# Experts' last layers: only the 192 unmasked outputs, high and low weights side by side in one 384-column moving operand

## What was changed

The weights of a last layer are kept as one tile `[128, 2, deep, 192]`, high and low beside each other. For every k, one product takes high activations against 384 columns (high and low weights), and one takes low activations against the 192 high columns and accumulates onto the low half of the bank. Each batch has its own bank (6 + b), in every last layer. VectorE adds both halves of each bank, so it does four additions of 192 columns in place of two of 256; the first 64 columns are copied once a turn. The cut of the weights on GpSimd leaves the 64 masked columns out and clears nothing.

```diff
+KEPT = C - MASKED
...
-        if n in LAST_LAYERS:
-
-            for k in range(0, CUT, C):
-                nc.gpsimd.memset(stage[p % 2][:, k:k + MASKED], 0.0).then_inc(s_hi.sem, 1)
-                s_hi.n += 1
-            pool.wait_ge(s_hi.sem, s_hi.n)
-        nc.gpsimd.tensor_copy(flat(hi[n])[:, c:c + CUT], stage[p % 2][:, :]).then_inc(s_hi.sem, 1)
+        nc.gpsimd.tensor_copy(spot(hi, p), raw(p)).then_inc(s_hi.sem, 1)
...
+        w_last = {n: sb(n, [128, 2, WIDE[n][0], KEPT], F32R) for n in LAST_LAYERS}
...
-        s_down, s_sum = sig("expert_out", 4), sig("expert_added", 4)
+        s_down, s_main, s_sum = sig("expert_out", 4 * B), sig("expert_main_added", 4 * B), sig("expert_added", 4 * B)
...
                     if func == "out":
                         downs += 1
-                        if downs > 2:
-                            pe.wait_ge(s_sum.sem, s_sum.at(t, downs - 2))
-                        else:
-                            pe.wait_ge(s_sum.sem, s_sum.at(t, downs + 2, back=1))
                         for b in range(B):
+                            if downs > 1:
+                                pe.wait_ge(s_sum.sem, s_sum.at(t, B * (downs - 2) + b + 1))
+                            else:
+                                pe.wait_ge(s_sum.sem, s_sum.at(t, B * 3 + b + 1, back=1))
                             tok = slice(ETT * b, ETT * b + ETT)
-                            last = three_passes(ps[:, 6 + downs % 2, C * b:C * b + C],
-                                                lambda k: hi[src][:, k, tok], lambda k: lo[src][:, k, tok],
-                                                lambda k: wh[:, k, :], lambda k: wl[:, k, :], ins,
-                                                ahead=(lambda: pe.wait_ge(s_lo.sem, s_lo.at(t, cut_no[written[src][1]] + 1)))
-                                                if b == 0 else None)
-                        last.then_inc(s_down.sem, s_down.up())
+                            for k in range(ins):
+                                if b == 0 and k == 2:
+                                    pe.wait_ge(s_lo.sem, s_lo.at(t, cut_no[written[src][1]] + 1))
+                                mm(ps[:, 6 + b, 0:2 * KEPT].rearrange("p (a c) -> p a c", a=2), hi[src][:, k, tok],
+                                   w_last[name][:, :, k, :], start=(k == 0), stop=False, skip_group_check=True)
+                                last = mm(ps[:, 6 + b, KEPT:2 * KEPT], lo[src][:, k, tok], wh[:, k, :],
+                                          start=False, stop=(k == ins - 1), skip_group_check=True)
+                            last.then_inc(s_down.sem, s_down.up())
...
-                    dve.wait_ge(s_down.sem, s_down.at(t, downs))
+                    if downs == 1:
+                        ve.tensor_copy(acc[:, :, 0:MASKED], total[:, :, 0:MASKED])
                     for b in range(B):
-                        last = ve.scalar_tensor_tensor(acc[:, b, :], ps[:, 6 + downs % 2, C * b:C * b + C],
-                                                       wt[:, b, e:e + 1], total[:, b, :], ALU.mult, ALU.add)
-                    last.then_inc(s_sum.sem, s_sum.up())
+                        dve.wait_ge(s_down.sem, s_down.at(t, B * (downs - 1) + b + 1))
+                        ve.scalar_tensor_tensor(acc[:, b, MASKED:C], ps[:, 6 + b, 0:KEPT], wt[:, b, e:e + 1],
+                                                total[:, b, MASKED:C], ALU.mult, ALU.add).then_inc(s_main.sem, s_main.up())
+                    for b in range(B):
+                        dve.wait_ge(s_main.sem, s_main.at(t, B * (downs - 1) + b + 1))
+                        ve.scalar_tensor_tensor(acc[:, b, MASKED:C], ps[:, 6 + b, KEPT:2 * KEPT], wt[:, b, e:e + 1],
+                                                acc[:, b, MASKED:C], ALU.mult, ALU.add).then_inc(s_sum.sem, s_sum.up())
                     dve.wait_ge(s_sum.sem, s_sum.at(t))
```

More of the change, by code:

```diff
@@ L1502, in cut_weights, with spot, raw @@
     end = len(pieces) if end is None else end
+    def spot(tiles, p):
+        n, c = pieces[p]
+        if n in LAST_LAYERS:
+            return tiles[n][:, c // C:(c + CUT) // C, :]
+        return flat(tiles[n])[:, c:c + CUT]
+    def raw(p):
+        if pieces[p][0] in LAST_LAYERS:
+            return stage[p % 2][:, :].rearrange("p (k c) -> p k c", c=C)[:, :, MASKED:C]
+        return stage[p % 2][:, :]
     def load(p):
@@ L1517, in cut_weights @@
         pool.wait_ge(s_raw[p % 2].sem, 16 * (p // 2 + 1))
-        if n in LAST_LAYERS:
-            for k in range(0, CUT, C):
-                nc.gpsimd.memset(stage[p % 2][:, k:k + MASKED], 0.0).then_inc(s_hi.sem, 1)
-                s_hi.n += 1
-            pool.wait_ge(s_hi.sem, s_hi.n)
-        nc.gpsimd.tensor_copy(flat(hi[n])[:, c:c + CUT], stage[p % 2][:, :]).then_inc(s_hi.sem, 1)
+        nc.gpsimd.tensor_copy(spot(hi, p), raw(p)).then_inc(s_hi.sem, 1)
         s_hi.n += 1
         pool.wait_ge(s_hi.sem, s_hi.n)
-        nc.gpsimd.tensor_tensor(flat(lo[n])[:, c:c + CUT], stage[p % 2][:, :], flat(hi[n])[:, c:c + CUT], ALU.subtract
-                                ).then_inc(s_lo.sem, 1)
+        nc.gpsimd.tensor_tensor(spot(lo, p), raw(p), spot(hi, p), ALU.subtract).then_inc(s_lo.sem, 1)
         if p + 1 == len(pieces) or pieces[p + 1][0] != n:
@@ L1576, in expert_phase @@
         v = lambda name, h: vec[:, VECS.index(name), h:h + 1]
-        w_hi, w_lo = (dict(keep["w_" + part], **{n: sb(f"{n}_{part}", [128, WIDE[n][0], 128 * WIDE[n][1]], F32R)
-                                                 for n in MIDDLE + LATE}) for part in ("hi", "lo"))
+        w_last = {n: sb(n, [128, 2, WIDE[n][0], KEPT], F32R) for n in LAST_LAYERS}
+        w_hi, w_lo = (dict(keep["w_" + part], **{n: w_last[n][:, i, :, :] if n in LAST_LAYERS else
+                                                 sb(f"{n}_{part}", [128, WIDE[n][0], 128 * WIDE[n][1]], F32R)
+                                                 for n in MIDDLE + LATE}) for i, part in enumerate(("hi", "lo")))
         DEEP = {"h0": 4, "h1": 4, "h2": 2}
@@ L1708, in logits, with three_passes @@
                 last.then_inc(s_gate.sem, 1)
-            def three_passes(out, a_hi, a_lo, b_hi, b_lo, ins, ahead=None):
+            def three_passes(out, a_hi, a_lo, b_hi, b_lo, ins):
                 products = [(a(k), b(k)) for k in range(ins) for a, b in ((a_hi, b_hi), (a_hi, b_lo), (a_lo, b_hi))]
                 for n, (a, b) in enumerate(products):
-                    if ahead and n == 6:
-                        ahead()
                     last = mm(out, a, b, start=(n == 0), stop=(n == len(products) - 1))
@@ L1803, in gated @@
             def gated(t):
-                act.wait_ge(s_sum.sem, s_sum.at(t, 4))
+                act.wait_ge(s_sum.sem, s_sum.at(t, 4 * B))
                 f(acc[:, :, :], acc[:, :, :], ACT.Silu).then_inc(s_gated.sem, 1)
@@ L1831, in turn @@
                 if more:
-                    act.wait_ge(s_sum.sem, s_sum.at(t, 1))
+                    act.wait_ge(s_sum.sem, s_sum.at(t, B))
                     act.sem_inc(s_passed, 1)
@@ L1852, in _ @@
         def _(dve):
-            for q in (by["V"], s_lo, s_sum, s_out, s_times_s):
+            for q in (by["V"], s_lo, s_main, s_sum, s_out, s_times_s):
                 q.open(dve)
@@ L2002, in turn @@
                     dve_step.whole()
-                for q in (by["V"], s_lo, s_sum, dve_step):
+                for q in (by["V"], s_lo, s_main, s_sum, dve_step):
                     q.restart()
```

## The computation

```python
o0 = _gelu(xf @ e0_up.T) @ e0_down.T
o1 = jax.nn.silu(xf @ e1_w1.T) * (xf @ e1_w2.T) @ e1_down.T
o2 = _gelu(_gelu(_gelu(xf @ e2_l1.T) @ e2_l2.T) @ e2_l3.T) @ e2_l4.T
o3 = _gelu(_gelu(xf @ e3_down.T) @ e3_up.T) @ e3_out.T
moe = wts[:, 0:1] * o0 + wts[:, 1:2] * o1 + wts[:, 2:3] * o2 + wts[:, 3:4] * o3
moe = moe.reshape(B, T, C).at[:, :, :M].set(0.0)   # M = 64, C = 256
return x + moe
```

## The kernel as it stood

| what | value |
|---|---|
| time, median of 3 runs | 2629.74 us (2621.84 to 2636.45) |
| span of the profiled execution | 2620.9 us |
| PE busy over the span | 2411.6 us (92%) |
| PE busy in 2100 to 2600 us | all of it, at granted clock 1.00 |
| DVE busy in 2100 to 2600 us | 56% to 62% |
| one turn of the expert phase | 42.8 us |

### Profiler output for the unedited kernel

One profiled execution on the slowest core, in us unless ns is written; L12 is line 12 of the kernel. 1 busy time (PEld: TensorE's weight loads), 2 busy tenths in 40 slices (PEclk: granted clock), 3 DMA queues, 4 the chain that ended last, 5 costly groups with the idle time before them and its releaser, 6 DMA issues. The chain is left out here.

```text
span 2620.9 us, 70945 instructions
## 1 busy us (share of the span) xinstructions
PE 2411.6 (92%) x28128; PEld 1743.3 (67%) x28128; DVE 1925.4 (73%) x3789; ACT 1276.5 (49%) x1940; POOL 189.2 (7%) x362
## 2 busy tenths in 40 slices
PE   5989889999888887699999999999999999999999
PEld 4777777777777776233333334333369999999999
DVE  6877777777777775598888888898746565656565
ACT  3333333333333331146676666676764545455454
POOL 0000000000000000302011011111350000000000
PEclk9999999999999999599999999999999999999999
DMA  2000011000000000212111121120220101010100
GB/s 79 14 23 22 23 26 27 23 22 22 22 23 22 23 18 19 54 44 78 33 51 45 34 55 37 35 62 6 70 77 26 38 22 40 21 40 20 40 22 27
DMA packets 144248, 90.48 MB, mean 35 GB/s; under 512 B 74688, under 2 KB 136768, under 8 KB 143872
## 3 DMA queue, kind: packets, MB, share of 16 engines
q1 hardware_dynamic: 141008, 79.92, 11.1%
q0 software_dynamic: 1840, 6.03, 0.7%
q10 hardware_dynamic: 1152, 0.79, 0.1%
HBM read 57.02 MB, written 29.36 MB: 33 GB/s over the span
## 5 line engine op out<-in xcount | busy, mean ns | idle before, releaser
L1412 DVE TENSOR_REDUCE a_mx<-ps 128x1 f32<-128x512 f32 (+3 forms) x1152 | 688.8, 655 | 111.5 <-PE ps L1245 56.4
L1388 ACT ACTIVATE a_pt<-ps 128x1024 f32<-128x1024 f32 (+3 forms) x640 | 540.0, 896 | 314.5 <-PE ps L1263 313.8
L1284 PE MATMUL ps<-a_pt,a_v_st 128*32 128x512 f32 (+3 forms) x2560 | 304.0, 547 | 1.1 <-POOL a_pt L1198 1.0
L1980 DVE TENSOR_TENSOR e_h_lo<-v_all,e_h_hi 128x512 fp32r<-128x512 f32 x208 | 151.0, 727 | 157.4 <-ACT e_h_hi L1830 154.5
L1263 PE MATMUL ps<-arena 64*128 64x512 bf16 (+7 forms) x1280 | 197.4, 353 | 19.6 <-ACT a_pt L1388 9.7
L1240 PE MATMUL ps<-arena 64*128 64x512 bf16 (+3 forms) x640 | 196.8, 364 | 18.8 <-DMA arena<-q_scratch 11.6
L1263 PE MATMUL ps<-a_qa,a_ka 64*128 64x512 bf16 (+7 forms) x1280 | 188.7, 352 | 15.2 <-ACT a_pt L1388 9.7
L1240 PE MATMUL ps<-a_ka,a_qa 64*128 64x512 bf16 (+3 forms) x640 | 186.9, 352 | 2.4 <-DVE a_mx L1412 1.1
L1828 ACT ACTIVATE v_all<-ps 128x512 f32<-128x512 f32 x176 | 104.4, 593 | 128.1 <-PE ps L1716 124.9
L1240 PEld LDWEIGHTS ps<-arena 64*128 64x128 bf16 x640 | 58.4, 96 | 161.1 <-DVE a_mx L1412 129.2
L1240 PEld LDWEIGHTS ps<-a_ka,a_qa 64*128 64x128 bf16 x640 | 57.7, 95 | 145.0 <-DVE a_mx L1412 124.7
(11 more groups left out here) (338 smaller groups left out, 5668.6 us busy)
## 6 DMA issues: line engine op xcount, KB each, us to landing
v_all<-o_scratch SPq DMA_DIRECT2D x256, 32.0 KB
o_scratch<-a_o_sb SPq DMA_DIRECT2D x31, 256.0 KB, 2.5
q_scratch<-r_q_part SPq DMA_DIRECT2D x192, 32.0 KB, 1.5
k_scratch<-r_k_part SPq DMA_DIRECT2D x192, 32.0 KB, 1.5
a_ka<-k_scratch SPq DMA_DIRECT2D x192, 32.0 KB, 1.8
a_qa<-q_scratch SPq DMA_DIRECT2D x192, 32.0 KB, 1.8
arena<-k_scratch SPq DMA_DIRECT2D x180, 32.0 KB, 1.9
arena<-q_scratch SPq DMA_DIRECT2D x180, 32.0 KB, 1.8
```

The costliest lines, as they stand in the source:

```text
L1284: last = mm(po[32 * h:32 * h + 32, off:512], v_st[b][:, j, h, :], pt[h // 2][g % 2][:, h % 2, off:512], start=(j == 0), stop=(j == 4 * qc ...
L1388: nc.scalar.activation(pt[x][g % 2][:, :, off:512], sc[x][:, :, off:512], ACT.Exp).then_inc(s_p[x], 1)
L1412: ve.tensor_reduce(mx[:, place_of(h0):place_of(h0) + heads, qt, kc], pm[:, k % RING, 0:heads * width].rearrange("p (h w) -> p h w", h=head ...
L1980: ve.tensor_tensor(lo[dst][:, o:o + 2, :], tmp[m % 2][:, :, :], hi[dst][:, o:o + 2, :], ALU.subtract).then_inc(s_lo.sem, s_lo.up())
```

## On the chip

The kernel now needs 2.5% more time.

The changed kernel takes 2697.32 us (median, 2695.21 to 2700.51), against 2633.09 us for the kernel before in the same comparison: a ratio of 1.0253, 95% interval 1.0223 to 1.0283. It is 64 us slower. The direction was forecast; the time lies inside the range of 2622 to 2722 us, but the rise is twice the 32 us of the sum.

What follows compares the result with a forecast made beforehand. It took TensorE's gapless fp32r products to set the expert phase's pace: 3.0 us saved per turn (48 us), but e1_down's wait and stalls at the squares made it net +2.0 us per turn, +32 us: 2662 us, range 2622 to 2722.

Steps and rivals of the forecast that it cites:

- the 32 us of the sum: Whole kernel: the forecast rise, from a net +2.0 us per turn of the expert phase.
- e1_down waits for the third add: End of a turn: e1_down must wait until VectorE has added expert 3; first bank free at about 2276.5.
- VectorE's chain isn't pulled forward: Before expert 3's add: chain hangs on e3_up's end (2264.14) through ScalarE's square roots; faster e2_l4 and e3_out do not help.
- e1_down then ends near 2278.7: Behind the wait for expert 3's add: e1_down ends there instead of at 2276.5, +2.2 us.
- the price of the new products: Four last layers: 0.173 + 0.093 us replace each 0.36 us triple; 0.75 us less per layer, 3.0 us per turn.
- the only layer that keeps its gain: Last layers of a turn: only e0_down was to keep its 0.75 us.
- The rival in which a narrow product runs at plain fp32's rate: Last layers: 192-column product takes some 0.35 us, a triple 0.52 us, time about 2720 us; no separate chance given.
- the squares: In front of the squares expert 0's add grows by 0.8 us, so TensorE stalls some 0.6 us.
- the +2.0 predicted: One turn of the expert phase: net change of +2.0 us, +32 us in all.
- without the wait the saving would stay: e1_down: if the third add came early enough not to hold it, time would be 2582 us; no separate chance given.
- the 48 us: Four last layers over all 16 turns: total saving from the cheaper products, 3.0 us per turn.

Runs made afterwards that it cites:

- e3_out: Not a run: a last layer in the kernel, expert 3's, directly before e1_down; VectorE adds its result.
- e3_up: Not a run: a layer in the kernel, followed by e2_l4; it ends at 2264.14 in the profile before the change.

## Review

### Why the prediction was right in its direction and too small by half

**The main cause.** The kernel became slower because its last layers now all use the same two PSUM banks. The last layer of a turn (e1_down) follows the one before it (e3_out) directly, so TensorE must stand still until VectorE has added e3_out's result, 3.8 us a turn, and in that gap its granted clock falls to half. With banks of its own for e1_down, and everything else of the change kept, the kernel took 2639.81 us instead of 2697.32 us, against 2629.24 us before. With the wait kept but TensorE busy in it with 30 products of no use, it took 2664.59 us. So of the 68 us, about 33 are the half clock, 25 the rest of the wait, and 10 other costs of the change. The lengths of the expert phase in the profiled executions (changed kernel 762.5 us, with TensorE busy in the wait 725.3, with own banks 699.8, before 689.7) give 37, 25.5 and 10 us of 73.

On the bank itself: the Trainium skill, PSUM — Partial Sum Buffer, "The four PSUM rules", says that one matmul's output fits in one bank, 512 fp32 columns. By that, two batches of 384 columns need two banks for each layer, where two of 256 shared one. No run here tried to put more in a bank.

**Right: e1_down waits for the third add, and VectorE's chain isn't pulled forward.** The prediction hung the third add, by way of ScalarE's square roots, on the end of the layer e3_up and put e1_down's start 12.4 us after it (2276.5 less 2264.14). Measured: 12.31 us (e3_up's last product is followed by e2_l4 at 2299.45, e1_down begins at 2311.76), against 9.46 us before:

```profile
2299.45 0.34 PE L1754 MATMUL ps<-e_e_l,e_h_hi 128*128 128x384 f32 x1
2311.76 0.69 PE L1754 MATMUL ps<-e_e_down,e_h_hi 128*128 128x384 f32 x1 [3.71 <-DVE v_all L1972]
```

With the shared banks alone, put into the kernel before, the time rose by 30.4 us, which shows the same wait without the new products.

**Wrong: the clock.** "e1_down then ends near 2278.7" took all products behind the gap at full speed; the half clock was put at nothing. That is the step that failed. A gap of 3.76 us was followed by 5.5 us at a granted clock of 0.50: e1_down lasted 4.38 us (2263.96 to 2268.34), where eight pairs at 0.285 us are 2.28 us, and the next layer's 24 products 3.48 us, where they took 2.87 us before. Together this is 2.7 us a turn. With the gap filled by other products a turn was 2.60 us shorter and the clock stayed at 1.00. The Trainium skill, TensorE: Matmul & The Clock Gate, "Why this matters for your kernels", warns of idle gaps between bursts of matmuls, behind which the array is back at half its clock. The trace agrees here: the clock was 0.50 behind a gap of 3.76 us. The prediction's own numbers hold a long gap: 2276.5 for its end, less 2272.1 for the end of e3_out (2273.60, less 0.75 us each for e2_l4 and e3_out), so 4.4 us.

**Slightly off: the price of the new products.** The sum had 0.173 + 0.093 = 0.266 us for a wide and a narrow product. They take 0.285 us (0.197 from wide to narrow, 0.088 back), so a layer saves 0.60 us and not 0.75 us, 2.4 us a turn and not 3.0. e0_down, the only layer that keeps its gain, became 0.48 us shorter (3.06 to 2.58 us); it too waits for the cut of its second half. The rival in which a narrow product runs at plain fp32's rate did not come about.

**Right: the squares.** VectorE's longer first add moves the squares, and TensorE waits for them up to 0.3 us a turn (3.3 us in 13 turns); with its slower start the stretch is 0.5 us longer, where 0.6 was predicted.

The turn closes with these terms: later start of e1_down +2.85, e1_down itself +1.50, the slow start of the next layer +0.61, e0_down -0.48, the squares +0.52, together +5.00 us; the turn grew by 5.01 us. Without the 2.7 us of the clock it is +2.3 us, near the +2.0 predicted.

**Wrong: that without the wait the saving would stay.** The prediction said that if the third add came early enough not to hold e1_down, the 48 us would stay and the time be 2582 us. With the wait taken away the kernel took 2639.81 us, against 2629.24 us before: nothing of the 48 us is left. With banks of its own for e1_down the turn was 43.65 us, 0.86 us longer than before, although TensorE had 2.4 us less to do. A shorter layer only brings TensorE sooner to what ScalarE and VectorE have not finished. In one turn it waited 0.76 us for the second cut of e1_down's input, and in the next 0.78 us at e0_down for a cut of the same kind. The second of these waits, and then the waits of TensorE in that run from 2000 to 2640 us for such cuts and for the squares (total us, times, the longest):

```profile
2252.86 0.44 PE L1758 MATMUL ps<-e_e_down,e_h_hi 128*128 128x384 f32 x1 [0.78 <-DVE e_h_lo L1998]
```

```profile
PE ps L1758 <- DVE e_h_lo L1998: 21.7, 28, 0.8
PE ps L1702 <- ACT v_all L1799: 3.2, 13, 0.3
```

How much of this comes from VectorE's longer adds and how much from the products being faster stays open; no run separated them.

### What to carry to other kernels

When a change widens a layer's output so that two neighbouring layers must share banks, look for the reader of the first: its place in its own engine's queue, not its duration, is what the second layer will wait for. Price an idle gap of TensorE with what the clock does after it: here a gap of 3.8 us cost another 2.7 us in the products behind it, a gap of 1.6 us nothing, and one of 2.04 us was followed by half clock once. A kernel whose TensorE shows no gap need not be bound by TensorE alone: where the other engines are only just in time, fewer products turn into waits.

### What the runs showed of the hardware that was not expected

The clock fell inside the gap of 3.76 us and stayed at 1.2 GHz for 5.5 us of unbroken products in the turn shown; behind gaps of 1.59 and 0.76 us it stayed at 2.4 GHz. Between these and 3.76 us, the length of a gap alone doesn't tell. Ahead of the expert phase's first product TensorE is idle for 2.28 or 2.29 us in every run, behind the same last products of attention. With own banks for e1_down the clock was 0.50 behind it, in the run with 30 products of no use 1.00 (these two programs do the same up to there). The first product, and the stretch from it on, of the one and then of the other:

```profile
1937.93 0.79 PE L1722 MATMUL ps<-arena,e_l_hi 128*128 128x256 f32 x2 [2.29 <-ACTq L59]
1936.42 0.50 PE L1722 MATMUL ps<-arena,e_l_hi 128*128 128x256 f32 x2 [2.29 <-ACTq L59]
```

```profile
1938.00:1943.90 5.90, 5.90 (x28) 5.90 (x29) 5.04 (x5) 4.63 (x8) 4.88 (x6) 0.50 0.16 51
1936.50:1943.00 6.50, 6.50 (x55) 6.50 (x56) 6.09 (x6) 6.38 (x11) 5.42 (x7) 1.00 0.28 81
```

What decides it no run here shows. At the lower clock a pair of products took 0.533 us against 0.285 us, a factor of 1.87. An fp32r product of 192 columns is as quick per column as one of 256: its share of a pair is 0.09 us, 0.12 us is that of 256 columns, and no step to a slower rate shows between these two widths.
